# Two-layer routed convolution on one core: half of the last image's stores issued by ScalarE

## The chip, the cores and the metric

One core of a Trainium2 chip runs the kernel. The time is device time of one execution in microseconds (us), lower being better; several executions are timed and the median is given. One further execution was taken by the hardware profiler, and all rows shown here come from it.

## What is computed

The input x holds 16 images of 32 channels of 96 x 96 numbers in float32. Cut to what matters, the reference is:

```python
h  = groupnorm(x)                       # 32 groups: one channel each
gate = softmax(mean(h) @ gate_w.T + gate_b)         # 7 experts, per image
kw1, kb1 = sum_e gate[e]*experts_w1[e] + conv1_w, gate @ experts_b1 + conv1_b
kw2, kb2 = sum_e gate[e]*experts_w2[e] + conv2_w, gate @ experts_b2 + conv2_b
out1 = relu(conv3x3(h, kw1, kb1))       # the image's own kernel
out  = x + h + conv3x3(out1, kw2, kb2)
```

## The kernel before, in words

**Layout.** Row 4k+g of an image lies in partition group g (32 channels each, so 4 x 32 = 128 partitions), as row k of 24. A group's rows in HBM are therefore runs of 96 numbers (384 bytes) with three other groups' rows between them, and one transfer serves one partition group: each load or store of an image is four transfers, one for each g.

**Work on an image.** The image comes into one of six buffers `img`. VectorE (DVE) and GpSimd (POOL) work out the normalisation and the gate, ScalarE (ACT) writes the normalised image as two half-precision parts, TensorE (PE) runs the first convolution in five groups of rows (`conv1_group`, four groups of 5 rows and a rest), ACT applies the relu (`hidden`), ACT copies the hidden image to a shifted layout (`cross2`), and PE runs the second convolution, again in five groups (`conv2_group`). After each of these groups DVE adds the result in PSUM onto the image in place (`finish`, line 867) and raises the semaphore `fin_ok` by one. The images follow one another in a software pipeline: each engine has a hand-written list of steps, `schedule(slot, ...)`, and the engines wait for one another by semaphores.

**Stores.** All stores are issued by SP, from `store` (lines 259 to 271; the transfer is line 270). For images 0 to 14 there are two pieces of rows, groups 0 to 2 and groups 3 to 4, each with a wait for `fin_ok` and four transfers of 180 KB or 108 KB. For the last image there are four pieces: groups 0 and 1 together (4 transfers of 120 KB), group 2 (60 KB each), group 3 (60 KB each) and group 4, which has 4 rows only (48 KB each). At the end SP waits on line 335 until each buffer's semaphore `stored` counts all stores.

**Queues.** ACT issues the loads of weights and small tables at the start of the program (lines 552 to 563) and no transfer after that. Its last work is `cross2` of image 15 (line 654).

Of the kernel before, what the change touches and what calls it, by code (L numbers as in the profile page):

```python
# [23 lines left out]
MIXED = 2  # L24
EARLY = 3
PARTS = 4


class Sample:
# [27 lines left out]
def build(nc, x, w1, b1, w2, b2, ew1, eb1, ew2, eb2, gw, gb, out):  # L57
    N, C, H, W = x.shape
    E = ew1.shape[0]
    G = P // C  # L60
    NB = H // G
    NS = NB + 1
    RP = W + 2
    GRP = 5
    SPG = NS // GRP
# [10 lines left out]
    with ctx:  # L76
        def sb(name, shape, dt=F32):
            return ctx.enter_context(nc.sbuf_tensor(name, shape, dt))

        def sem(name):  # L80
            return ctx.enter_context(nc.semaphore(name))


        img = [sb(f"img{i}", [P, NB, W]) for i in range(RING)]
# [64 lines left out]
        stored = [sem(f"stored{i}") for i in range(RING)]  # L149
# [36 lines left out]
        fin_ok = sem("fin_ok")  # L186
# [14 lines left out]
        def halves(t):  # L201

            return t[0:P // 2], t[P // 2:P]
# [9 lines left out]
        def later(t):  # L213

            return t.number - MIXED + 1
# [5 lines left out]
        def half_rows(h):  # L221
            return h * NB // 2, (h + 1) * NB // 2

        def run(step, s, offset, first, *args):
            t = s.plus(offset)
            if first <= t.number < N:
                step(t, *args)

        def schedule(slot, begin, last):
            for s in range(begin, last + 1):  # L230
                slot(Sample(s))
# [8 lines left out]
        @block.sync  # L240
        def _(sp):
            xv = x.rearrange("n c (k g) w -> n g c k w", g=G)
            ov = out.rearrange("n c (k g) w -> n g c k w", g=G)

            def load(t):
                if t.at_least(RING):
                    sp.wait_ge(stored[t.ring], STORE * (t.lap + 1))
                for g in range(G):
                    sp.dma_start(img[t.ring][g * C:(g + 1) * C, :, :],  # L249
                                 xv[t.number, g]).then_inc(x_in[t.ring], 16)  # L250

            def load_early(t):
                for arrived, h in ((x_half[t.ring], 0), (x_in[t.ring], 1)):
                    b0, b1 = half_rows(h)
                    for g in range(G):
                        sp.dma_start(img[t.ring][g * C:(g + 1) * C, b0:b1, :],  # L256
                                     xv[t.number, g, :, b0:b1, :]).then_inc(arrived, 16)

            def store(t, half):


                if t.known(N - 1):
                    pieces = (((0, 2), (2, 3)), ((3, 4), (4, GRP)))[half]
                else:
                    pieces = (((0, 3),), ((3, GRP),))[half]
                for g0, g1 in pieces:
                    b0, b1 = g0 * SPG, min(g1 * SPG, NB)
                    sp.wait_ge(fin_ok, t.number * GRP + g1)
                    for g in range(G):
                        sp.dma_start(ov[t.number, g, :, b0:b1, :],  # L270
                                     img[t.ring][g * C:(g + 1) * C, b0:b1, :]).then_inc(stored[t.ring], 16)

            def cross1(t):
                sp.wait_ge(lo1_ok, t.number + 1)
                for half, d0 in ((0, 0), (1, 1)):
                    sp.dma_start(halves(c1[t.parity])[half][:, :, d0:d0 + NB, :].rearrange("p a b w -> p a (b w)"),
                                 halves(a1[t.parity])[half].rearrange("p a b w -> p a (b w)")
                                 ).then_inc(crossed1[t.ring], 16)

            def cross1_early(t, part, h):  # L280

                b0, b1 = half_rows(h)
                if part == HI:
                    sp.wait_ge((hi_half, hi1_ok)[h], t.number + 1)
                    done = crossed1_high[t.ring][h]
                else:
                    sp.wait_ge((lo_half, lo1_ok)[h], t.number + 1)
                    done = (crossed1_low[t.ring], crossed1[t.ring])[h]
                for half in range(2):
                    sp.dma_start(halves(c1[t.parity])[half][:, part, half + b0:half + b1, :].rearrange("p b w -> p (b w)"),  # L290
                                 halves(a1[t.parity])[half][:, part, b0:b1, :].rearrange("p b w -> p (b w)")
                                 ).then_inc(done, 16)

            def cross_weights(t):

                sp.wait_ge(w_ok, later(t))
                st, cr = wts[t.number % WSETS][STRAIGHT], wts[t.number % WSETS][CROSSED]
                for a, b in ((0, 1), (1, 0)):
                    sp.dma_start(halves(cr)[a].rearrange("p v a b -> p (v a b)"),  # L299
                                 halves(st)[b].rearrange("p v a b -> p (v a b)")).then_inc(w_crossed[t.ring], 16)  # L300

            first, second, third, fourth, fifth = (Sample(i) for i in range(5))
            load_early(first)
            load_early(second)
            cross1_early(first, HI, 0)
            cross1_early(first, HI, 1)
            load(third)
            cross1_early(first, LO, 0)
            cross1_early(second, HI, 0)
            cross1_early(first, LO, 1)  # L310
            cross1_early(second, HI, 1)
            cross1_early(second, LO, 0)
            cross1_early(second, LO, 1)
            load(fourth)
            cross1_early(third, HI, 0)
            cross1_early(third, HI, 1)
            cross_weights(third)
            load(fifth)
            cross1_early(third, LO, 0)
            cross1_early(third, LO, 1)  # L320
            store(first, 0)
            store(first, 1)
            cross1(fourth)

            def slot(s):
                run(load, s, 2, 5)
                run(cross_weights, s, 0, 3)
                run(store, s, -2, 1, 0)
                run(store, s, -2, 1, 1)
                run(cross1, s, 1, 4)  # L330

            schedule(slot, 3, 17)
            for b in range(RING):
                images = len(range(b, N, RING)) + (2 if b == (N - 1) % RING else 1)
                sp.wait_ge(stored[b], STORE * images)
# [212 lines left out]
        def _(act):  # L548
# [176 lines left out]

            schedule(slot, 2, 15)


        @block.vector
        def _(dve):  # L730
# [303 lines left out]
        def _(pool):  # L1034
# [33 lines left out]
            def low_rows(t, q0, q1):  # L1068
                for q in range(q0, q1):
                    b0, b1 = q * NB // PARTS, (q + 1) * NB // PARTS  # L1070
                    last = nc.gpsimd.tensor_tensor(a1[t.parity][:, LO, b0:b1, 1:1 + W], xh[t.parity][:, b0:b1, :],  # L1071
                                                   a1[t.parity][:, HI, b0:b1, 1:1 + W], ALU.subtract)
                return last

            def low_early(t, h):
                pool.wait_ge((hi_half, hi1_ok)[h], t.number + 1)
                pool.wait_ge((xh_half, xh_ok)[h], t.number + 1)
                low_rows(t, h * PARTS // 2, (h + 1) * PARTS // 2).then_inc((lo_half, lo1_ok)[h], 1)

            def low_part(t):  # L1080
                pool.wait_ge(hi1_ok, t.number + 1)
                pool.wait_ge(xh_ok, t.number + 1)
                low_rows(t, 0, PARTS).then_inc(lo1_ok, 1)

# [63 lines left out]
```

## Time and profile before

| | us |
|---|---|
| time, median of 3 runs | 345.15 |
| lowest and highest of the 3 | 344.61, 346.08 |
| time of the profiled execution | 345.82 |
| its span, first to last instruction | 344.0 |
| PE busy | 308.9 (90%) |
| DVE busy | 268.4 (78%) |
| ACT busy | 255.9 (74%) |
| POOL busy | 185.9 (54%) |

The span and the busy times are of the profiled execution; 1.82 us of its own time lie outside the span. PEld is TensorE's loading of weights, SPq and ACTq are the transfers that SP and ACT issue. Busy shares are means over a pipeline with a start, a long middle and an end, and the change touches the end alone, so the stretch to read is the last 30 us.

### The profile page before, as it was taken

How to read it: one execution, taken by the hardware profiler on the slowest of the kernel's cores; microseconds unless marked ns; L12 is line 12 of the kernel's file. 1: busy time of each engine (PE TensorE's matmuls, PEld its weight loads, DVE VectorE, ACT ScalarE, POOL GpSimd, SP SyncE). 2: the span in 40 equal slices, each digit the busy share in tenths (PEclk: the TensorE clock that was granted, in tenths of full speed). 3: DMA queues.
4: the chain of work that ended last, by engine and by line, in shares of the span. 5: the costliest groups of instructions: out<-in, count | busy, mean ns of one | idle time of the engine just before them, and what ended most of it. 6: DMA issues, size and time to landing. Idle time of an engine off the chain costs nothing.

```text
span 344.0 us, 8153 instructions
## 1 busy us (share of the span) xinstructions
PE 308.9 (90%) x3225; PEld 218.6 (64%) x3225; DVE 268.4 (78%) x586; ACT 255.9 (74%) x304; POOL 185.9 (54%) x202
## 2 busy tenths in 40 slices
PE   1289999774699999999999999999999999999993
PEld 1276866441477787777677768677767767555552
DVE  5587869799498989888898989797988889582432
ACT  2368799659489797969797988879796979775710
POOL 5146704588366584838484858567483848630000
PEclk9999999997699999999999999999999999999998
DMA  9987828929995998999998979999899993845055
GB/s 178 166 184 166 182 56 176 238 42 214 246 214 134 212 195 192 218 221 182 204 220 203 219 181 213 213 209 187 191 209 221 183 203 91 197 105 139 1 142 134
DMA packets 110372, 60.90 MB, mean 177 GB/s; under 512 B 103166, under 2 KB 105470, under 8 KB 110334
## 3 DMA queue, kind: packets, MB, share of 16 engines
q1 hardware_dynamic: 109536, 59.79, 83.1%
q10 hardware_dynamic: 798, 0.60, 0.8%
q8 instruction: 25, 0.41, 0.5%
q14 instruction: 13, 0.11, 0.1%
HBM read 19.47 MB, written 18.87 MB: 111 GB/s over the span
## 4 chain that ended last, share of the span: by engine, by line
PE 66%; DVE 8%; DMA 8%; ACT 5%; issue 5%; SPq 4%; POOL 3%; ACTq 0%; DVEq 0%
PE pg L410 64%; DMA wts<-wts 7%; DVE stats L738 2%; SPq L249 2%; POOL a L1071 2%; DMA img<-in_x 2%; DVE wts L831 1%; PE pset L377 1%; ACT a L590 1%; DVE wts L846 1%; SPq L299 1%; DVE img L867 1%; SPq L256 1%; ACT wts L628 1%; ACT c L654 1%
## 5 line engine op out<-in xcount | busy, mean ns | idle before, releaser
L410 PE MATMUL pg<-a,wts 128*64 128x480 f16 (+1 forms) x1440 | 290.0, 361 | 9.5 <-DMA wts<-wts 7.9
L410 PE MATMUL pg<-c,wts 128*64 128x480 f16 (+1 forms) x1440 | 291.3, 365 | 4.3 <-ACT a L644 4.3
L410 PEld LDWEIGHTS pg<-c,wts 128*64 128x64 f16 x1440 | 152.5, 109 | 52.1 <-ACT a L644 4.0
L410 PEld LDWEIGHTS pg<-a,wts 128*64 128x64 f16 x1440 | 153.0, 109 | 44.9 <-DMA wts<-wts 10.0
L1071 POOL TENSOR_TENSOR a<-xh,a 128x576 f16<-128x576 f32 x64 | 78.6, 1261 | 39.4 <-ACT xh L575 21.6
L654 ACT COPY c<-a 64x2352 f32<-64x2352 f32 (+2 forms) x48 | 71.8, 1497 | 2.3 <-DVE a L852 1.9
L867 DVE SCALAR_TENSOR_TENSOR img<-pg,img 128x480 f32<-128x480 f32 (+1 forms) x80 | 48.4, 634 | 23.8 <-PE pg L410 22.8
L791 DVE SCALAR_TENSOR_TENSOR mix<-bank,gate,mix 128x386 f32<-128x386 f32 x84 | 63.1, 752 | 2.0
L1094 POOL TENSOR_SCALAR img<-img,col 128x1152 f32<-128x1152 f32 x32 | 55.4, 1739 | 1.5
L644 ACT ACTIVATE a<-pg,col 128x480 f16<-128x480 f32 x80 | 52.8, 660 | 0.0
L1059 POOL TENSOR_TENSOR col<-col,minus_half 128x1 f32<-128x1 f32 x16 | 13.2, 825 | 72.0 <-DVE col L764 72.0
L738 DVE BATCH_NORM_STATS2 stats<-img 128x6 f32<-128x384 f32 x96 | 45.7, 545 | 2.6 <-DMA img<-in_x 2.6
L575 ACT ACTIVATE xh<-img,col 128x2304 f32<-128x2304 f32 (+1 forms) x19 | 37.9, 2008 | 8.7 <-POOL col L1064 8.5
L644 ACT ACTIVATE natural<-pg,col 128x480 f32<-128x480 f32 x40 | 26.3, 659 | 24.0 <-PE pg L410 24.0
L590 ACT ACTIVATE a<-img,col 128x2304 f16<-128x2304 f32 (+2 forms) x20 | 38.3, 1928 | 7.1 <-POOL col L1064 7.1
L644 ACT ACTIVATE hid<-pg,col 128x480 f32<-128x480 f32 x40 | 26.4, 661 | 16.9 <-PE pg L410 16.9
L852 DVE TENSOR_TENSOR a<-natural,a 128x480 f16<-128x480 f32 x40 | 29.2, 733 | 11.9 <-ACT a L644 11.8
L852 DVE TENSOR_TENSOR a<-hid,a 128x480 f16<-128x480 f32 x40 | 26.0, 654 | 5.4 <-ACT a L644 5.3
L846 DVE TENSOR_TENSOR wts<-mix,wts 128x384 f16<-128x384 f32 x14 | 12.1, 866 | 8.1 <-ACT wts L628 8.1
L1064 POOL TENSOR_SCALAR col<-col 128x1 f32<-128x1 f32 x16 | 13.6, 852 | 0.0
L357 PE MATMUL pg<-ident,padded 128*128 128x128 f32 x24 | 4.8, 375 | 7.2 <-DVE padded L881 7.2
L1088 POOL TENSOR_TENSOR col<-col 128x1 f32<-128x1 f32 x16 | 7.2, 448 | 7.1 <-DVE col L839 7.0
(67 smaller groups left out, 148.1 us busy)
## 6 DMA issues: line engine op xcount, KB each, us to landing
img<-in_x SPq DMA_DIRECT2D x56, 288.0 KB, 6.7
c<-a SPq DMA_DIRECT2D x26, 588.0 KB, 6.6
out<-img SPq DMA_DIRECT2D x60, 180.0 KB, 3.0
out<-img SPq DMA_DIRECT2D x60, 108.0 KB, 2.7
c<-a SPq DMA_DIRECT2D x24, 147.0 KB, 2.5
wts<-wts SPq DMA_DIRECT2D x28, 96.0 KB, 3.1
img<-in_x SPq DMA_DIRECT2D x16, 144.0 KB, 5.1
out<-img SPq DMA_DIRECT2D x4, 120.0 KB, 2.1
```

Of the source, the lines that this page charges most:

```text
L410: last = nc.tensor.matmul(pg[g][side * 64:side * 64 + 64, at:at + nb * W].rearrange("p (b w) -> p b w", w=W), wts[s.number % WSETS][kind][ ...
L575: return nc.scalar.activation(xh[t.parity][:, b0:b1, :], img[t.ring][:, b0:b1, :], ACT.Identity, bias=c[:, NBIAS:NBIAS + 1], scale=c[:, RS ...
L590: return nc.scalar.activation(a1[t.parity][:, HI, b0:b1, 1:1 + W], img[t.ring][:, b0:b1, :], ACT.Identity, bias=c[:, NBIAS:NBIAS + 1], sca ...
L644: last = nc.scalar.activation(o, pg[g][:, 0:SPG * W].rearrange("p (b w) -> p b w", w=W), ACT.Relu, bias=c[:, B1:B1 + 1], scale=HS / WS)
L654: return nc.scalar.copy(d[:, :, b0 * r:b1 * r], a[:, :, (b0 + first) * r:(b1 + first) * r])
L738: last = nc.vector.bn_stats(stats[t.ring][:, j, :], flat[:, j * SC:(j + 1) * SC])
L791: nc.vector.scalar_tensor_tensor(out=mix[:, (e + 1) % 2, :, :], in0=bank[:, e, :, :], scalar=gate[t.ring][:, e:e + 1], in1=bank[:, E, :, : ...
L846: nc.vector.tensor_tensor(st[:, :, LO, :], mix[:, E % 2, :, 0:TAPS], st[:, :, HI, :], ALU.subtract).then_inc(w_ok, 1)
L852: nc.vector.tensor_tensor(a2[s.parity][:, LO, j0:j1, 1:1 + W], hid_of(s, g), a2[s.parity][:, HI, j0:j1, 1:1 + W], ALU.subtract).then_inc(l ...
L867: nc.vector.scalar_tensor_tensor(out=r, in0=pg[g][:, 0:(b1 - b0) * W].rearrange("p (b w) -> p b w", w=W), scalar=1.0 / (WS * HS), in1=r, o ...
L1071: last = nc.gpsimd.tensor_tensor(a1[t.parity][:, LO, b0:b1, 1:1 + W], xh[t.parity][:, b0:b1, :], a1[t.parity][:, HI, b0:b1, 1:1 + W], ALU. ...
L1094: last = nc.gpsimd.tensor_scalar(img[t.ring][:, b0:b1, :], img[t.ring][:, b0:b1, :], c[:, RS1:RS1 + 1], c[:, RB:RB + 1], ALU.mult, ALU.add)
```

## The change

For the last image SP issues the stores of partition groups 0 and 1 only, and ACT those of groups 2 and 3, with the same four pieces and the same waits for `fin_ok`. ACT's part stands behind all its other work. The number of transfers, their sizes and the semaphores they raise are the same.

```diff
+LAST_PIECES = (((0, 2), (2, 3)), ((3, 4), (4, 5)))
...
             def store(t, half):
 
-
-                if t.known(N - 1):
-                    pieces = (((0, 2), (2, 3)), ((3, 4), (4, GRP)))[half]
-                else:
-                    pieces = (((0, 3),), ((3, GRP),))[half]
+                last = t.known(N - 1)
+                pieces = LAST_PIECES[half] if last else (((0, 3),), ((3, GRP),))[half]
                 for g0, g1 in pieces:
                     b0, b1 = g0 * SPG, min(g1 * SPG, NB)
                     sp.wait_ge(fin_ok, t.number * GRP + g1)
-                    for g in range(G):
+                    for g in range(G // 2 if last else G):
                         sp.dma_start(ov[t.number, g, :, b0:b1, :],
                                      img[t.ring][g * C:(g + 1) * C, b0:b1, :]).then_inc(stored[t.ring], 16)
...
             schedule(slot, 2, 15)
+
+            def store_last():
+                t = Sample(N - 1)
+                ov = out.rearrange("n c (k g) w -> n g c k w", g=G)
+                for g0, g1 in LAST_PIECES[0] + LAST_PIECES[1]:
+                    b0, b1 = g0 * SPG, min(g1 * SPG, NB)
+                    act.wait_ge(fin_ok, t.number * GRP + g1)
+                    for g in range(G // 2, G):
+                        act.dma_start(ov[t.number, g, :, b0:b1, :],
+                                      img[t.ring][g * C:(g + 1) * C, b0:b1, :]).then_inc(stored[t.ring], 16)
+
+            store_last()
```

The end of SP's list before, the four pieces of the last image (the three numbers are partitions x rows x columns):

```order
L270 DMA out<-img 32x10x96 [waits fin_ok]
L270 DMA out<-img 32x10x96 x3
L270 DMA out<-img 32x5x96 [waits fin_ok]
L270 DMA out<-img 32x5x96 x3
L270 DMA out<-img 32x5x96 [waits fin_ok]
L270 DMA out<-img 32x5x96 x3
L270 DMA out<-img 32x4x96 [waits fin_ok]
L270 DMA out<-img 32x4x96 x3
L76 UNCONDITIONAL_BRANCH [waits stored3,stored4,stored2,stored5,stored1,stored0]
```

The same place with the change:

```order
L268 DMA out<-img 32x10x96 [waits fin_ok]
L268 DMA out<-img 32x10x96
L268 DMA out<-img 32x5x96 [waits fin_ok]
L268 DMA out<-img 32x5x96
L268 DMA out<-img 32x5x96 [waits fin_ok]
L268 DMA out<-img 32x5x96
L268 DMA out<-img 32x4x96 [waits fin_ok]
L268 DMA out<-img 32x4x96
L77 UNCONDITIONAL_BRANCH [waits stored3,stored4,stored2,stored5,stored1,stored0]
```

Each piece has two transfers on SP where it had four. The end of ACT's list before, where the last image's `cross2` is the end of its work:

```order
L644 ACTIVATE natural<-pg,col 128x480 [waits lo2_ok,conv1_ps]
L644 ACTIVATE a_1<-pg,col 128x5x96
L654 COPY c_1<-a_1 64x2352 [waits conv2_ps,lo2_ok]
L654 COPY c_1<-a_1 32x2x49
L654 COPY c_1<-a_1 64x2x1127
L76 UNCONDITIONAL_BRANCH
```

The same place with the change:

```order
L652 COPY c_1<-a_1 64x2352 [waits conv2_ps,lo2_ok]
L652 COPY c_1<-a_1 32x2x49
L652 COPY c_1<-a_1 64x2x1127
L733 DMA out<-img 32x10x96 [waits fin_ok]
L733 DMA out<-img 32x10x96
L733 DMA out<-img 32x5x96 [waits fin_ok]
L733 DMA out<-img 32x5x96
L733 DMA out<-img 32x5x96 [waits fin_ok]
L733 DMA out<-img 32x5x96
L733 DMA out<-img 32x4x96 [waits fin_ok]
L733 DMA out<-img 32x4x96
L77 UNCONDITIONAL_BRANCH
```

Eight transfers in four pairs, each pair with its own wait, have come behind ACT's last copy; nothing stands behind them.

## Rows read from the trace of the kernel before

**Rows 1.** The chain that ended last, from 310 us: start, length, what.

```profile
309.94 28.92 PE pg L410 x278
...
338.89 0.56 DVE img L867
```

**Rows 2.** Timeline of DVE, the last image's finishes: start, length, what, idle before.

```profile
333.74 0.66 DVE L867 SCALAR_TENSOR_TENSOR img<-pg,img 128x480 f32<-128x480 f32 x1 [1.18 <-PE pg L410]
335.58 0.66 DVE L867 SCALAR_TENSOR_TENSOR img<-pg,img 128x480 f32<-128x480 f32 x1 [1.18 <-PE pg L410]
337.42 0.66 DVE L867 SCALAR_TENSOR_TENSOR img<-pg,img 128x480 f32<-128x480 f32 x1 [1.18 <-PE pg L410]
338.89 0.56 DVE L867 SCALAR_TENSOR_TENSOR img<-pg,img 128x384 f32<-128x384 f32 x1 [0.81 <-PE pg L410]
```

**Rows 3.** Timeline of SP's issues, last image: all 16 merged, then single ones.

```profile
334.43 7.76 SPq L270 DMA_DIRECT2D out<-img  x16
...
334.43 0.32 SPq L270 DMA_DIRECT2D out<-img  x1
334.79 0.46 SPq L270 DMA_DIRECT2D out<-img  x1
...
336.37 0.48 SPq L270 DMA_DIRECT2D out<-img  x1
...
338.36 0.45 SPq L270 DMA_DIRECT2D out<-img  x1
...
340.31 0.46 SPq L270 DMA_DIRECT2D out<-img  x1
...
341.76 0.43 SPq L270 DMA_DIRECT2D out<-img  x1
```

**Rows 4.** DMA issues from 325 us on: count, KB each, median us from issue to landing.

```profile
out<-img SPq DMA_DIRECT2D x4, 180.0 KB, 2.8
...
out<-img SPq DMA_DIRECT2D x8, 60.0 KB, 1.8
...
out<-img SPq DMA_DIRECT2D x4, 48.0 KB, 1.7
```

**Rows 5.** Busy time by stretch; the last three numbers: PE clock, DMA share, GB/s.

```profile
336.00:337.00 1.00, 1.00 (x13) 0.54 (x10) 0.24 (x1) 0.00 (x0) 0.00 (x0) 1.00 0.94 231
...
340.00:341.00 1.00, 0.00 (x0) 0.00 (x0) 0.00 (x0) 0.00 (x0) 0.00 (x0) 1.00 0.51 128
...
342.00:343.00 1.00, 0.00 (x0) 0.00 (x0) 0.00 (x0) 0.00 (x0) 0.00 (x0) 0.50 0.43 103
```

**Rows 6.** SP's own waits, the last one: us in total, times, longest.

```profile
SPq L335 <- DMA out<-img: 1.2, 1, 1.2
```

**Rows 7.** DMA issues from 334.75 to 335.1 us: the second store of the first piece.

```profile
out<-img SPq DMA_DIRECT2D x1, 120.0 KB, 2.1
```

**Rows 8.** Timeline of ACT, its last work.

```profile
323.19 4.52 ACT L654 COPY c<-a 64x2352 f32<-64x2352 f32 x3 [0.73 <-DVE a L852]
```

**Rows 9.** Timeline at the program's start, where SP and ACT both issue.

```profile
0.72 0.41 ACTq L552 DMA_DIRECT2D natural<-in_L_conv_experts_w  x1
0.72 0.38 SPq L256 DMA_DIRECT2D img<-in_x  x1
1.17 0.45 SPq L256 DMA_DIRECT2D img<-in_x  x1
1.17 0.47 ACTq L553 DMA_DIRECT2D natural<-in_L_conv_experts_w  x1
```

**Rows 10.** DMA issues of the first 14 us: count, KB each, median us to landing.

```profile
img<-in_x SPq DMA_DIRECT2D x16, 144.0 KB, 5.1
natural<-in_L_conv_experts_w ACTq DMA_DIRECT2D x2, 144.0 KB, 4.2
```

**Rows 11.** The page's DMA queues: packets, MB, share of 16 engines over the span.

```profile
q14 instruction: 13, 0.11, 0.1%
```

## The prediction

> **What bounds the kernel now.** I read the chain of waits first. Its last pieces are 28.92 us of matmuls and the last image's last finish on DVE, which starts at 338.89 and takes 0.56 us, so ends at 339.45 [rows 1]. The span ends at 344.0. So for the last 4.55 us no compute engine does anything: the program waits for stores. What the change can touch lies in these 4.55 us; all before them is set by PE, and the change gives PE, DVE and POOL not one instruction more or less.
>
> What fills the 4.55 us is in SP's timeline. The last image's 16 stores are issued without a pause from 334.43 for 7.76 us [rows 3], that is 0.485 us for each. The finishes that release the four pieces end at 333.74 + 0.66 = 334.40, 336.24, 338.08 and 339.45 [rows 2]. The first piece is issued 0.03 us after its finish. The second is issued at 336.37, the third at 338.36 and the fourth at 340.31 [rows 3]: 0.13, 0.28 and 0.86 us behind their finishes. SP is late with the last piece because it is still issuing the piece before, and then needs three more steps until the very last store goes out at 341.76. That one lands about 1.7 us later [rows 4], at 343.46; SP's wait for it, 1.2 us after its last issue has ended at 342.19, says the same [rows 6]. Another 0.55 us end the program.
>
> Are the DMA engines themselves the limit? While the larger first piece moves they are busy for 0.94 of the time at 231 GB/s, but from 340 to 341 for 0.51 at 128 GB/s, and from 342 to 343 for 0.43 at 103 GB/s [rows 5]. A store of 48 KB is 49,152 bytes, 0.21 us at 231 GB/s, against a step of 0.485 us from issue to issue. At the end the issuing sequencer is the bound, and half of its instructions now go elsewhere.
>
> **The change part by part.**
>
> *SP issues two stores for each piece instead of four.* A pair of issues after a wait stands in the rows: the first at 334.43, the second at 334.79 for 0.46, ending at 335.25 [rows 3], so 0.82 us for a pair. Finishes are at least 1.37 us apart (338.08 to 339.45), so SP now waits at each of the four pieces and carries no backlog. The fourth pair then goes out at 339.45 + 0.03 = 339.48 and 339.48 + 0.36 = 339.84, where the last store had gone out at 341.76. That is 1.92 us earlier.
>
> *ACT issues the other two.* ACT's last copy starts at 323.19 and three of them take 4.52, so it is free from 327.71 [rows 8], 6.7 us ahead of the first piece, and nothing stands behind the new waits. No compute is delayed; this part costs nothing on ACT, and there is 6.7 us of cover. What it may cost is that an issue is slower there or beside SP's. At the start of the program both engines issue at the same time: the first two of each start together, at 0.72 and 1.17, and last 0.38 and 0.45 on SP, 0.41 and 0.47 on ACT [rows 9]. So ACT can issue as fast as SP and beside it, and the step between the first two is 0.45 there, against 0.36 at the end of the program. Bounds for the last issue: 339.84 by the one, 339.93 by the other. I take the middle, 339.88, as neither row is a pair of stores on two queues.
>
> *Four stores now go out within 0.4 us.* Before, each 48 KB store had the DMA engines to itself and landed after 1.7 us. Now 196 KB are there at once and share the 16 engines. The nearest row is the second store of the first piece: with the one ahead of it, 240 KB go out 0.36 us apart from idle engines, and it lands after 2.1 us [rows 7]. So the last store lands between 1.7 us (as if alone) and 2.1 us after its issue; with 192 of 240 KB, and half of it on a second queue, I take 1.8. The third piece doesn't stand in the way: its last stores go out at about 338.5 and land 1.8 us later [rows 4], when the fourth piece's bytes start to move.
>
> The Trainium skill's page "DMA: Bandwidth & Descriptors" speaks against such a split: its section "Rules for kernel authors" says of two transfers to disjoint partition halves "Don't bother", since both run on the same 16 engines, and its section "Issuing engines are not separate DMA queues" says that issuing from several engines saves only issue time, usually small beside the DMA. By that rule alone the sum would be near zero. Here the rows give 0.485 us of issue for 0.21 us of transfer, so the issue time is the larger of the two.
>
> *Eight more instructions and their waits on ACT.* They have to be fetched. The page counts 13 packets on an instruction queue that take 0.1% of 16 engines' span, 0.001 x 16 x 344 / 13 = 0.4 us each [rows 11]. Whose they are it doesn't say. ACT has 6.7 us of idle time for one, so I take nothing; if it fell between the last two pieces it would cost at most 0.4 us. On the start and the middle of the program the change has no hold: other images' stores are as before.
>
> **Sum.** The last store is issued at 339.88 and lands at 341.68 in place of 343.46: 1.78 us less. Ends: 339.84 + 1.7 = 341.54, a gain of 1.92; 339.93 + 2.1 = 342.03, a gain of 1.43. The 0.55 us behind it stay. The profiled execution, 345.82 us with 1.82 outside its span, would take 344.04, its span 342.2. It lies 0.67 us above the median of the runs shown, 345.15, so against that median I get 343.37, said as **343.4 us**, 0.5% less.
>
> **Rivals.**
>
> *The transfers take over as the bound.* With issue out of the way the packets of two queues might take turns on the engines so that the last store lands as late as the stores do in a pile. The longest landing of a store near the end is 2.8 us, for four of 180 KB issued together [rows 4]. Then the last lands at 339.84 + 2.8 = 342.64, a gain of 0.8 and 344.3 us. For it: the engines are at 0.94 in the first piece already [rows 5], and the first piece now comes faster. Against: there are only 192 KB in the last piece, and a pause before it. The Trainium skill's rule on disjoint halves, named above, is this rival's; in what the trace shows of 340 to 343 us, engines idle for half of the time, it does not hold. Chance 0.10.
>
> *The two queues slow each other far more, and the time rises.* The one place where the trace has both queues at work is the start, and there a transfer of 144 KB takes 5.1 us to land on SP and 4.2 us on ACT [rows 10], more than twice what any store at the end takes. If that came from the two queues and not from the pile (16 loads of 144 KB), the last store would land at 339.84 + 4.2 = 344.04, or + 5.1 = 344.94, later than now by 0.6 or 1.5 us: 345.7 to 346.6 us. It decides from a landing of 343.46 - 339.84 = 3.62 us on. The Trainium skill's page "DMA: Bandwidth & Descriptors", section "Queues, rings and completion order", has each engine go round-robin between queues packet by packet; no row here shows the order of packets. Against it: a store of 48 KB among 192 KB is a small part of what was in flight at the start. Chance 0.04.
>
> *No gain.* If SP and ACT took turns in making their transfers ready, 16 issues would still need 7.76 us, and the time would stay 345.15. For it: nothing at the end of this trace has ACT issue. Against: both start together at the program's start with the step of one alone [rows 9]. That the change doesn't do what it says can be left out, as the order of ACT's and SP's instructions shows it. Chance 0.06.
>
> **How the numbers follow.** The forecast, a gain of 1.43 to 1.92 us, has the other 0.80. A measurement of this kernel can tell about 0.5%, 1.73 us, from no change, and the forecast lies right on it: of its 0.49 us width 0.19 lie above and 0.30 below, but its centre at 1.78 lies above. I give 0.6 of it to the upper side: faster 0.48. Slower by over 0.5% needs 1.7 us more, which only the worst end of the second rival comes near: 0.02. The rest, 0.50, is within 0.5%. The range starts from the largest gain and the lowest run shown, 345.15 - 1.92 - 0.54 = 342.7, and goes up to the smallest gain of the forecast and the highest run, 345.15 - 1.43 + 0.93 = 344.7, which takes in the first rival at 344.3. Outside it are the other two rivals with 0.10 and about as much for odd runs.
>
> **What the profile after would show.** Right: two issues of SP and two of ACT (line 733) within about 0.5 us after each finish; the last issue at 339.8 to 340.0 if the matmuls end as before; a landing of the 48 KB stores of 1.7 to 2.1 us; DMA share over 0.8 between 340.3 and 341.3; a span of 342.0 to 342.6. Wrong: 48 KB stores that land after 2.8 us or more (first two rivals); issues of ACT and SP that alternate with steps near 0.9 us (no gain); ACT's first issue of a piece more than 0.3 us behind SP's (a fetch or a slower wait); or a finish of the last image that has moved, which would mean that the change reaches further back than I see.

## The result and the profile after

The median of 22 runs is 343.76 us (341.99 to 344.99), against 345.49 us for 22 runs of the kernel before (343.79 to 346.72). The ratio is 0.9956 with a 95% interval of 0.9942 to 0.9971: 0.44% or 1.52 us less, with an interval of 1.0 to 2.0 us. That is clearly not zero, but 0.5% lies inside the interval. Single runs of either kernel spread by some 3 us, about twice the effect, so times alone could not say why. The measure for the rest is the **tail**, from the end of the last finish to the end of the span, which each profile shows to 0.1 us. It was 344.0 - 339.45 = 4.55 us before [rows 1, 2].

The last finishes on DVE with the change (timeline of DVE):

```profile
337.72 0.66 DVE L877 SCALAR_TENSOR_TENSOR img<-pg,img 128x480 f32<-128x480 f32 x1 [1.18 <-PE pg L408]
339.20 0.56 DVE L877 SCALAR_TENSOR_TENSOR img<-pg,img 128x384 f32<-128x384 f32 x1 [0.81 <-PE pg L408]
```

The span of that execution (the view of cores):

```profile
core 0: 342.9 us, clock 0.984
```

So the tail is 342.9 - 339.76 = **3.14 us**, 1.41 less. The last finish itself ends 0.31 us later than in the profile before, one execution against another; the span is 1.1 us shorter. The issues of both queues, first all eight of each queue merged (such a row takes in the pauses between issues), then the last two pieces one by one:

```profile
334.74 5.84 SPq L268 DMA_DIRECT2D out<-img  x8
334.74 5.90 ACTq L733 DMA_DIRECT2D out<-img  x8
...
338.41 0.32 SPq L268 DMA_DIRECT2D out<-img  x1
338.42 0.37 ACTq L733 DMA_DIRECT2D out<-img  x1
338.77 0.44 SPq L268 DMA_DIRECT2D out<-img  x1
338.82 0.46 ACTq L733 DMA_DIRECT2D out<-img  x1
339.78 0.32 SPq L268 DMA_DIRECT2D out<-img  x1
339.79 0.38 ACTq L733 DMA_DIRECT2D out<-img  x1
340.14 0.44 SPq L268 DMA_DIRECT2D out<-img  x1
340.19 0.45 ACTq L733 DMA_DIRECT2D out<-img  x1
```

Each queue issues its pair right after its finish and then stands idle until the next: the finishes end at 338.38 and 339.76, the pairs begin at 338.41 and 339.78. The row of SP without a pause [rows 3] is gone. The very last issue, ACT's at 340.19, is 0.43 us behind the finish, where it was 341.76 - 339.45 = 2.31 us. That is 1.88 us of issue time gained, of which 1.41 us reach the end of the span.

Where the difference stays shows in the landings, DMA issues from 323 us on (count, KB each, median us to landing):

```profile
out<-img SPq DMA_DIRECT2D x4, 60.0 KB, 1.8
out<-img ACTq DMA_DIRECT2D x4, 60.0 KB, 2.0
out<-img SPq DMA_DIRECT2D x2, 48.0 KB, 1.7
out<-img ACTq DMA_DIRECT2D x2, 48.0 KB, 1.9
```

By these medians of two, SP's stores of 48 KB land as before [rows 4] and ACT's need 0.2 us more. The second store of each queue alone (the same view cut to 340.50 to 340.58) takes longer on both:

```profile
out<-img SPq DMA_DIRECT2D x1, 48.0 KB, 1.9
out<-img ACTq DMA_DIRECT2D x1, 48.0 KB, 2.1
```

ACT's, the very last, lands at 340.19 + 2.1 = 342.3, and SP's final wait says so from its side (SP's own waits); SP's last issue ends at 340.58:

```profile
SPq L333 <- DMA out<-img: 1.7, 1, 1.7
```

The stretches (PE clock, DMA share, GB/s at the end of each row) show the engines busier than before but not full, 0.64 and 0.47 against 0.51 and 0.43 [rows 5], and 0.75 in the microsecond in which nearly all of the last piece moves:

```profile
340.00:341.00 1.00, 0.00 (x0) 0.00 (x0) 0.00 (x0) 0.00 (x0) 0.00 (x0) 1.00 0.64 158
341.00:342.00 1.00, 0.00 (x0) 0.00 (x0) 0.00 (x0) 0.00 (x0) 0.00 (x0) 1.00 0.47 119
...
340.60:341.60 1.00, 0.00 (x0) 0.00 (x0) 0.00 (x0) 0.00 (x0) 0.00 (x0) 1.00 0.75 189
```

### The profile page after: what moved, and what is told of

It is laid out like the page before. It is cut to its first block, busy times and chain, and to the rows that moved or that the text cites. A ratio compares the mean times of both kernels' runs of the same rounds, so it can differ in the third digit from the quotient of the medians.

```text
span 342.9 us, 8153 instructions
## 1 busy us (share of the span) xinstructions
PE 310.8 (91%) x3225; PEld 219.5 (64%) x3225; DVE 268.5 (78%) x586; ACT 255.7 (75%) x304; POOL 185.6 (54%) x202
## 4 chain that ended last, share of the span: by engine, by line
PE 66%; DVE 8%; DMA 8%; ACT 5%; issue 4%; SPq 4%; POOL 3%; ACTq 0%; DVEq 0%
PE pg L408 64%; DMA wts<-wts 7%; DVE stats L748 2%; SPq L250 2%; POOL a L1081 2%; DMA img<-in_x 2%; DVE wts L841 1%; PE pset L375 1%; ACT a L588 1%; DVE wts L856 1%; DVE img L877 1%; SPq L297 1%; SPq L257 1%; ACT wts L626 1%; ACT c L652 1%
```

## The experiments

Nine kernels were profiled once each, the last also timed. All tails are read as above, from two rows: the last finish and the span. Each is that of one execution. The first three pieces, which eight of these kernels store in the same way, land alike in all eight profiles to 0.1 us (120 KB after 2.4 us on SP and 2.7 on ACT, 60 KB after 1.8 to 1.9 and 2.0 to 2.1, medians), so a difference of 0.1 us between two tails is not read as real.

| kernel | span | last finish ends | tail | last issue behind the finish |
|---|---|---|---|---|
| before | 344.0 | 339.45 | 4.55 | 2.31 |
| the change | 342.9 | 339.76 | 3.14 | 0.43 |
| all 16 stores on ACT | 343.7 | 339.01 | 4.69 | 2.43 |
| first three pieces split | 341.7 | 338.08 | 3.62 | 1.33 |
| last piece split only | 342.2 | 338.50 | 3.70 | 1.38 |
| last piece, a quarter of the columns | 341.4 | 338.71 | 2.69 | 0.43 |
| last piece, stores cut in two | 343.0 | 339.31 | 3.69 | 1.39 |
| last piece, one row of four | 341.8 | 339.10 | 2.70 | 0.43 |
| last piece, SP three, ACT one | 343.2 | 340.04 | 3.16 | 0.86 |
| ACT ahead of SP by 0.35 us | 341.8 | 338.67 | 3.13 | 0.73 |
| ACT ahead of SP by 0.13 us | 342.5 | 339.48 | 3.02 | 0.52 |

### All stores on ACT

```diff
-                    sp.wait_ge(fin_ok, t.number * GRP + g1)
-                    for g in range(G // 2 if last else G):
+                    if not last:
+                        sp.wait_ge(fin_ok, t.number * GRP + g1)
+                    for g in range(0 if last else G):
...
-                    for g in range(G // 2, G):
+                    for g in range(G):
```

> All 16 stores of the last image go out from ACT, none from SP. The measure is the tail, from the end of the last finish to the end of the span: 4.55 us before, 3.14 us with the change. Theory (one queue is one queue: the issuing sequencer sets the tail, whichever it is): steps of 0.46 to 0.5 us, the last piece starts 0.8 to 1.0 us behind its finish, 48 KB stores land after 1.7 us, tail 4.5 to 4.7 us. Rival (a store on ACT's queue lands later by nature, which would explain the 1.9 us that ACT's 48 KB stores take with the change): 48 KB stores land after 1.9 to 2.1 us with nothing on SP's queue, tail 4.8 to 5.0 us.

The last issue and the landings (timeline, DMA issues):

```profile
341.44 0.45 ACTq L734 DMA_DIRECT2D out<-img  x1
```

```profile
out<-img ACTq DMA_DIRECT2D x8, 60.0 KB, 1.8
out<-img ACTq DMA_DIRECT2D x4, 48.0 KB, 1.7
```

The tail is 4.69 us, and 48 KB land after 1.7 us. ACT's queue by itself does what SP's does, step and landing; the rival that it is slower by nature falls. Moving the stores off SP brings nothing; the gain comes from two sequencers issuing side by side.

### The two halves of the gain apart: backlog and last piece

First, only pieces 1 to 3 are split, the last piece is SP's:

```diff
-                    for g in range(G // 2 if last else G):
+                    for g in range(G // 2 if last and g1 < GRP else G):
...
-                for g0, g1 in LAST_PIECES[0] + LAST_PIECES[1]:
+                for g0, g1 in LAST_PIECES[0] + LAST_PIECES[1][:1]:
```

> Pieces 1 to 3 are split between SP and ACT, the four stores of the last piece are all SP's. Theory: SP has no backlog, so the last piece starts 0.03 us behind its finish and its fourth store goes out about 1.3 us behind the finish (0.03 + 0.36 + 0.46 + 0.48); with 1.7 us of landing and 0.55 us after it the tail is 3.6 us. Rival (only the split of the last piece counts): tail 4.5 us as before. Rival (the backlog is all that counts): tail 3.1 us as with the change.

Then only the last piece is split:

```diff
-                    for g in range(G // 2 if last else G):
+                    for g in range(G // 2 if last and g1 == GRP else G):
...
-                for g0, g1 in LAST_PIECES[0] + LAST_PIECES[1]:
+                for g0, g1 in LAST_PIECES[1][1:]:
```

> SP issues all of pieces 1 to 3 as before, and only the last piece is split. Theory: SP comes to the last piece 0.86 us late as before, issues its second store 0.48 us later, 1.34 us behind the finish, which lands after 1.7 us: tail 3.6 us; ACT's pair goes out within 0.5 us of the finish and lands long before. Rival (only the last piece's split counts): tail 3.1 us. Rival (SP's backlog is all): tail 4.5 us.

The last piece of the first of the two, on the timeline:

```profile
338.11 0.32 SPq L268 DMA_DIRECT2D out<-img  x1
338.46 0.43 SPq L268 DMA_DIRECT2D out<-img  x1
338.94 0.43 SPq L268 DMA_DIRECT2D out<-img  x1
339.41 0.43 SPq L268 DMA_DIRECT2D out<-img  x1
```

And of the second, where the rows of SP and ACT stand side by side:

```profile
338.53 0.36 ACTq L733 DMA_DIRECT2D out<-img  x1
...
338.92 0.45 ACTq L733 DMA_DIRECT2D out<-img  x1
339.37 0.46 SPq L268 DMA_DIRECT2D out<-img  x1
339.88 0.45 SPq L268 DMA_DIRECT2D out<-img  x1
```

In the first SP is on time (0.03 us behind the finish at 338.08) and needs four steps; in the second it is 0.87 us late (339.37 against 338.50) and needs two. Both end with a last issue 1.33 to 1.38 us behind the finish, and the tails are 3.62 and 3.70 us, near the 3.6 expected of each. Each half alone is worth about 0.9 us. Together they give 1.41 and not 1.8, although their issue times add up: each brings the last issue forward by 0.9 to 1.0 us, and both together by 1.88. What does not add up is the landing, 1.7 us in each of the two and 2.1 with the change.

### More issues for the same bytes

```diff
+                    step = 2 if t.known(N - 1) and g1 == GRP else NB
+                    for r0 in range(b0, b1, step):
+                        r1 = min(r0 + step, b1)
... (the transfer takes rows r0 to r1; the same in ACT's `store_last`)
-                sp.wait_ge(stored[b], STORE * images)
+                sp.wait_ge(stored[b], STORE * images + (LOAD if b == (N - 1) % RING else 0))
```

> As the change, but each store of the last piece is cut into two of two rows each (24 KB), so SP and ACT issue four each for the same bytes and the same number of packets. Theory (the issuing sequencers set the tail; four issues after a wait are 0.03 + 0.36 + 0.46 + 0.46, so the last goes out some 1.3 us behind the finish, and lands after 1.6 to 1.8 us): tail 3.5 to 3.6 us. Rival (with the change the bytes alone set the tail): tail 3.1 us, as with the change.

```profile
340.70 0.45 ACTq L739 DMA_DIRECT2D out<-img  x1
```

The last of ACT's four issues goes out at 340.70, 1.39 us behind the finish, and the tail is 3.69 us, a little above the 3.5 to 3.6 of the theory. The bytes are those of the change; two more steps on each sequencer cost 0.55 us. So with a last issue 1.3 us or more behind the finish, as in these three runs, the issues set the tail.

### Fewer bytes in the last piece

```diff
+                    w1 = W // 4 if t.known(N - 1) and g1 == GRP else W
...
-                        sp.dma_start(ov[t.number, g, :, b0:b1, :],
+                        sp.dma_start(ov[t.number, g, :, b0:b1, 0:w1],
```

(and so on in the other lines of the two stores)

> As the change, but each store of the last piece carries 24 of the 96 columns (12 KB instead of 48, in as many runs, so as many packets); the other 72 columns of these rows are not written. It asks why the last store lands 2.1 us after its issue and not 1.7. Theory (the bytes of four stores share the DMA engines): with a quarter of the bytes SP's and ACT's stores both land after about 1.6 us, tail 2.6 to 2.8 us. Rival (the number of packets, or the turn of the two queues, sets the order): ACT's stores still land 0.2 us or more behind SP's, tail 3.0 to 3.1 us.

```diff
+                    b1 = b0 + 1 if t.known(N - 1) and g1 == GRP else b1
```

(once for SP's stores, once for ACT's)

> As the change, but each store of the last piece carries one row of the four (12 KB in 32 packets of 384 bytes, against 128 packets of 96 bytes for the same bytes in the run with a quarter of the columns, whose tail was 2.67 us); three of these four rows are not written. Theory (bytes make the last store late): the same bytes give the same tail, 2.6 to 2.7 us. Rival (the number of packets makes it late too): a quarter of the packets lands earlier, tail 2.2 to 2.5 us.

Landings of the last piece, first with a quarter of the columns, then with one row:

```profile
out<-img SPq DMA_DIRECT2D x2, 12.0 KB, 1.5
out<-img ACTq DMA_DIRECT2D x2, 12.0 KB, 1.6
```

```profile
out<-img SPq DMA_DIRECT2D x2, 12.0 KB, 1.4
out<-img ACTq DMA_DIRECT2D x2, 12.0 KB, 1.6
```

Both tails are 2.7 us, 0.44 us less than with the change, for the same issues. Whether 12 KB come as 128 packets or as 32 makes no difference to the tail, so at this size the number of packets does not count, and the gain over the change is one of bytes. But ACT's stores still land 0.1 to 0.2 us behind SP's, and that lag is not one of bytes: the theory had both at 1.6.

### An uneven split

```diff
-                    for g in range(G // 2 if last else G):
+                    for g in range((3 if g1 == GRP else G // 2) if last else G):
...
-                    for g in range(G // 2, G):
+                    for g in range(3 if g1 == GRP else G // 2, G):
```

> As the change, but of the last piece SP issues three stores and ACT one. Theory (issue step and bytes both count): SP's third store goes out 0.85 us behind the finish and lands after 1.7 to 1.8 us: tail 3.1 to 3.3 us, hardly other than the even split's 3.13. Rival (only issue counts, landing always 1.7 us, so the even split should beat it by a whole step): tail 3.6 us. Rival (ACT's queue is the late one, so one store less on it helps): tail 2.9 us or less.

SP's third store goes out at 340.90, 0.86 us behind the finish, twice as late as the last store of the even split, and the tail is 3.16 us, the same. The landings of SP's second and of its third store (the view cut to each issue):

```profile
out<-img SPq DMA_DIRECT2D x1, 48.0 KB, 1.7
...
out<-img SPq DMA_DIRECT2D x1, 48.0 KB, 1.7
```

A step more or less no longer decides: with a last issue at 0.43 to 0.86 us the last store lands about 2.5 us behind the finish either way (0.43 + 2.1, 0.86 + 1.7). That is the second limit. But at 0.86 the landing is that of a lone store again, so this run stands where the two limits meet: a still later last issue, at 1.33 in the run with the first three pieces split, counts in full (3.62). SP's second store, which needed 1.9 us with the change, lands after 1.7 here, where ACT has no second store beside it.

### Which queue goes second

```diff
+                    if last and g1 == GRP:
+                        sp.wait_ge(late_ok, 1)
... (the tile `late` and the semaphore `late_ok` are new)
             schedule(slot, 3, 17)
+            nc.vector.memset(late[:, 0:128], 0.0)
+            nc.vector.memset(late[:, 128:256], 0.0).then_inc(late_ok, 1)
```

> As the change, but for the last piece SP waits for two small memsets that DVE does behind the last finish, so ACT issues its two stores some 0.2 to 0.4 us ahead of SP's. It asks why ACT's 48 KB stores land after 1.9 us beside SP's 1.7 when both are issued together, though ACT's queue alone lands them in 1.7. Theory (of two stores issued together one queue's goes second, and with the change that is ACT's): ACT's stores now land after 1.7 to 1.8 us, as if alone, or the lag passes to SP's, which land after 1.8 to 2.0 us; tail 3.3 to 3.5 us. Rival (beside SP's queue, ACT's is the slower one whoever comes first): ACT's still land after 1.9 us or more and SP's after 1.7.

The last piece's issues (timeline) and landings (DMA issues):

```profile
338.70 0.32 ACTq L737 DMA_DIRECT2D out<-img  x1
339.05 0.45 ACTq L737 DMA_DIRECT2D out<-img  x1
339.05 0.32 SPq L272 DMA_DIRECT2D out<-img  x1
339.40 0.44 SPq L272 DMA_DIRECT2D out<-img  x1
```

```profile
out<-img ACTq DMA_DIRECT2D x2, 48.0 KB, 1.6
out<-img SPq DMA_DIRECT2D x2, 48.0 KB, 1.7
```

Ahead of SP, ACT's first issue takes 0.32 us and not 0.38, and its stores land after 1.6 us. So the lag does not belong to ACT's queue. The tail was expected at 3.3 to 3.5 us and is 3.13: a delay of 0.35 us for SP's pair cost nothing. Its stores land after 1.7 us, although the first of them goes out together with ACT's second (both at 339.05).

With one memset of 64 columns in place of two of 128, SP comes 0.13 us behind ACT (339.51 and 339.64):

```diff
-            nc.vector.memset(late[:, 0:128], 0.0)
-            nc.vector.memset(late[:, 128:256], 0.0).then_inc(late_ok, 1)
+            nc.vector.memset(late[:, :], 0.0).then_inc(late_ok, 1)
```

> As the run in which ACT issues first, but SP waits for one small memset instead of two, so SP's pair goes out about 0.17 us behind ACT's in place of 0.35. Theory (the four stores land one after another, and what counts is that no two are issued at once while the last still goes out early): last issue some 0.55 us behind the finish, landing after 1.7 to 1.8 us, tail 2.9 us, 0.2 less than with the change. Rival (the engines' work on four stores is the bound by now, and the order of issues moves nothing): tail 3.1 us. The time against the kernel before: 0.995 to 0.996 by either, 0.2 us being too little to be seen in times.

The landings (DMA issues), medians of two, and then SP's last store alone:

```profile
out<-img ACTq DMA_DIRECT2D x2, 48.0 KB, 1.7
out<-img SPq DMA_DIRECT2D x2, 48.0 KB, 1.8
...
out<-img SPq DMA_DIRECT2D x1, 48.0 KB, 1.9
```

Now SP's stores are the later ones, by 0.1 us, where with the change ACT's were, by 0.2. The tail is 3.02 us, between the two expectations (2.9 and 3.1) and 0.1 below the change, which is as much as the rounding of the span. The theory had the last store land after 1.7 to 1.8 us; it took 1.9, which speaks for the rival, that the order moves nothing. Its time is 0.9949 of the kernel before (0.993 to 0.9968), not to be told from the 0.9956 (0.9942 to 0.9971) of the change. Nothing is to be had from the order of these issues that these runs could show.

## Why the prediction was right, and where it was off

The bound was the one named: SP's issues in the last 4.55 us. The first three pieces go out with their finishes, SP has no backlog, and the last issue came 0.43 us behind the finish, as forecast (339.88 - 339.45). ACT's wait and its eight issues cost no compute that shows: the last finish came 0.31 us later than in the profile before, but over the nine experiments it came anywhere from 338.08 to 340.04. No fetch shows between ACT's issues, which start with SP's.

The term that was mis-sized is the landing of the last store, "with 192 of 240 KB, and half of it on a second queue, I take 1.8". It was 2.1, the far end given for it [rows 7], so the tail shrank by 1.41 us against 1.78 forecast, beside the smaller end of 1.43. The discount for the second queue had no row behind it: a straight line between the prediction's own two rows, 1.7 us for 48 KB and 2.1 for 240, would have given an estimate of 2.0 for 192 KB. The runs put the 0.4 us over a lone store's 1.7 down to two things. The queue that issues second lands 0.1 to 0.2 us behind the first (1.4 to 1.5 and 1.6 even for 12 KB, and gone when ACT goes first). And there are the bytes of four stores at once: SP's second store needs 1.9 us, and 1.7 when ACT's second store is not there. How much of the 0.44 us with a quarter of the bytes is due to that can't be split cleanly, as a smaller store also lands sooner by itself.

The first rival, transfers as the bound, was partly in: not at a landing of 2.8 us, but the even split, the uneven one and both staggered ones end within 0.15 us of each other, while a quarter of the bytes takes 0.44 us off. The engines were not full, though. A DMA share of over 0.8 was named as a sign of being right; it was 0.51 between 340.3 and 341.3 as named, and 0.75 with the window moved by the 0.31 us of the later finish. The Trainium skill's rule in "DMA: Bandwidth & Descriptors", section "Rules for kernel authors", that two transfers to disjoint halves aren't worth it, did not hold for the kernel as it was (0.485 us of issue for 0.21 us of transfer, tail 4.55 to 3.14). From the change on, the three runs with another split or another order of the last piece move the tail by 0.12 us at most. The rival of a rise fell: the last store landed after 2.1 us where it needed 3.62, and the longest landing of any split store in that profile, the second 120 KB on ACT, was 2.9 us:

```profile
out<-img ACTq DMA_DIRECT2D x1, 120.0 KB, 2.9
```

The rival without gain fell with the issue rows: both queues start within 0.01 us.

On whether the gain exceeds 0.5% the forecast was undecided, 0.48 for more and 0.50 for less. The measured 0.44% has both in its interval. The 343.76 us lie 0.36 above the predicted 343.4: the kernel before was at 345.49 in the longer series, 0.34 above the median that the forecast started from. By these two medians the gain is 1.73 us, almost the forecast 1.78. That closeness is luck: the ratio gives 1.52 and the tail 1.41, and the interval is 1.0 us wide. The span of the profile, 342.9, is above the 342.0 to 342.6 that were named; without the 0.31 us of the later finish it would be 342.6.

## What to carry to other kernels

Where the last stores of a program are small, compare the step from issue to issue on their queue with the time that the bytes of one store take: here 0.485 us against 0.21, and a second issuing engine that has nothing left to do takes its half without holding up any compute. Look for the backlog too: about half of the gain came from pieces before the last, whose issues made the queue late for it. When the issues are out of the way, the landing of the last bytes is what is left, and neither the split nor the order moved it here by more than 0.12 us. An effect of 1.5 us among runs that spread by 3 is better read from the stretch of the profile where it arises than from times.

## What the runs showed of the hardware

- The first issue of the last piece behind its wait takes 0.32 to 0.33 us on SP, but 0.37 to 0.38 on ACT when SP issues at the same moment. In the runs where ACT goes ahead it is 0.32 there as well. SP's presence can't be the whole reason: with all stores on ACT, ACT's first issue of the first piece takes 0.35.
- Of two equal stores issued within 0.01 us, ACT's lands 0.1 to 0.2 us behind SP's, at 12 KB as at 48 KB; with ACT 0.13 us ahead, SP's are the later ones, by 0.1, which is as little as these views can tell. The packets show it too. From 340.65 to 340.85, with the first stores of the last piece just begun, SP's queue (q1) moved 87 of the 128 packets of its store and ACT's queue (q10) one:

```profile
q1 hardware_dynamic: 87, 0.03, 73.1%
q10 hardware_dynamic: 1, 0.00, 0.7%
```

  The engines were busy for 0.74 of that stretch, so ACT's store was not kept waiting by full engines alone. Whether the turn is taken in making the transfers ready or on the DMA engines was not settled by these runs.
- In the larger first piece, with two queues at work, 120 KB land after 2.4 us on SP and 2.7 on ACT (medians of two), against 2.1 from one queue, with more bytes there at once; the engines then moved 284 GB/s, against 231 from one queue [rows 5]. The share adds up the packets' times and can pass 1 with two queues:

```profile
336.00:337.00 1.00, 1.00 (x14) 0.52 (x12) 0.55 (x1) 0.00 (x0) 0.00 (x0) 1.00 1.10 284
```
